# A pair-interaction kernel in fp32: eight of 31 groups of pairs computed with the batch on the partitions, their sums taken by ScalarE

### What does this kernel compute?

```python
# feat_emb (2048, 32, 64), kernel (64, 496, 64), W (256, 496), b (256,), all float32
rows, cols = np.triu_indices(32, k=1)          # 496 pairs of fields
p = feat_emb[:, rows, :]
q = feat_emb[:, cols, :]
pij = jnp.einsum('bpe,dpe,bpd->bp', p, kernel, q)
y = pij @ W.T + b                              # (2048, 256)
```

### What was edited?

Eight groups (fields 8 to 23 against fields 24 to 31) become "batch" groups of four units. In a batch unit TensorE holds 128 batch columns of x still, four blocks of 64 x 32, and streams 512 kernel columns (eight pairs of 64). The result has the batch on the partitions and the pairs and embedding along the free dimension. VectorE multiplies it by x of eight fields in the same layout (`batch_x`), into a ring of three `batch_products`. ScalarE then adds up each pair's 64 products with an activation that has an accumulated output, 16 per unit, 2,048 in the kernel. These groups have no fold on GpSimd and no sum matmuls. At the end of a tile a "turn" slot transposes the 128 x 512 sums by matmuls with an identity into a terms buffer, and ScalarE copies it to SBUF as the fourth bank of pair sums. The batch units are spread among the 92 others: the first after ten, then one per 2.4. Rings of `firsts` and `seconds` go from 6 and 4 to 5 and 3, and the loads of x, its factors and the kernel are in a new order.

```diff
-FIRST_RING = 6
-SECOND_RING = 4
-DMA_RING = 4
+FIRST_RING = 5
+SECOND_RING = 3
+BATCH_RING = 3
...
+PLAIN = [("quad", 1, 0), ("quad", 2, 0), ("quad", 2, 1), ("quad", 3, 0), ("quad", 3, 1), ("quad", 3, 2), ("in", 0, None),
+         ("quad", 4, 0), ("quad", 4, 1), ("quad", 4, 2), ("quad", 4, 3), ("in", 1, None),
+         ("quad", 5, 0), ("quad", 5, 1), ("quad", 5, 2), ("quad", 5, 3), ("quad", 5, 4),
+         ("quad", 6, 0), ("quad", 6, 1), ("in", 2, None), ("quad", 7, 0), ("quad", 7, 1), ("quad", 7, 6)]
+P = len(PLAIN)
+
+
+BATCH_QUADS = (2, 3, 4, 5)
+GROUPS = PLAIN + [("batch", u, pr) for u in BATCH_QUADS for pr in range(2)]
 G = len(GROUPS)
-N = G * GROUP
-FIRST_OF_V = {v: GROUPS.index(("quad", v, 0)) for v in range(1, QUADS)}
+FACTOR_QUADS = (0, 1, 2, 3, 4, 6)
 IN_GROUP = [GROUPS.index(("in", g, None)) for g in range(3)]
+BATCH_UNITS = [(g, i) for g in range(P, G) for i in range(GROUP)]
+TURN = (G, 0)
+
+
+def unit_order():
+
+    order, m = [], 0
+    for n in range(GROUP * P):
+        while m < len(BATCH_UNITS) and n >= BATCH_FROM + BATCH_EVERY * m:
+            order.append(BATCH_UNITS[m])
+            m += 1
+        order.append(divmod(n, GROUP))
+    return order + [TURN]
+
+
+BATCH_FROM, BATCH_EVERY = 10, 2.4
+ORDER = unit_order()
+N = len(ORDER)
+POS = {unit: at for at, unit in enumerate(ORDER)}
...
+KERNEL_LOADS = [1, 2, 3, 2, 3, 4, 4, 6, 6]
+assert sum(KERNEL_LOADS) == G
+KERNEL_AT = {g: COLS * a for a, g in enumerate(KERNEL_ORDER)}
...
+def batch_pairs(g, h):
+
+    _, u, pr = GROUPS[g]
+    return [(4 * u + 2 * pr + h, FIELDS - 8 + e) for e in range(8)]
+
+
...
+            if kind == "batch":
+                out[h, :, at:at + COLS] = np.concatenate([kernel[:, pair_index(i, j), :].T for i, j in batch_pairs(g, h)], axis=1)
+                continue
...
         def home(t, g, i):
 
-            at = G * t + g
-            return (firsts[:, at % FIRST_RING], seconds[:, at % SECOND_RING])[i % 2][:, i // 2, :]
+            if g >= P:
+                return batch_products[:, batch_number(t, g, i) % BATCH_RING]
+            at = P * t + g
+            return (firsts[:, at % FIRST_RING], seconds[:, at % SECOND_RING])[i % 2][:, i // 2, :].rearrange("p (h b) -> p h b", h=2)
 
         def wait_home(eng, t, g, i):
 
-            before = G * t + g - (FIRST_RING, SECOND_RING)[i % 2]
+            if g >= P:
+                if batch_number(t, g, i) >= BATCH_RING:
+                    wait_summed(eng, batch_number(t, g, i) - BATCH_RING)
+                return
+            before = P * t + g - (FIRST_RING, SECOND_RING)[i % 2]
             if before >= 0:
-                if i % 2 and how_folded(*divmod(before, G)):
-                    wait_second_added(eng, *divmod(before, G))
+                if i % 2 and folded(*divmod(before, P)):
+                    wait_fold(eng, *divmod(before, P))
                 else:
-                    eng.wait_ge(rounds_summed, summed(*divmod(before, G)))
+                    eng.wait_ge(rounds_summed, summed(*divmod(before, P)))
 
         def factor(g, i):
 
             kind, a, u = GROUPS[g]
-            return inner_x[:, i] if kind == "in" else quad_x[:, u, i % 2, :].unsqueeze(1).to_broadcast([128, 2, COLS])
+            if kind == "in":
+                return inner_x[:, i]
+            source = batch_x[:, i, :] if kind == "batch" else quad_x[:, FACTOR_QUADS.index(u), i % 2, :]
+            return source.unsqueeze(1).to_broadcast([128, 2, COLS])
...
+                rows = slice(64 * h, 64 * h + 64)
+                x_rows = x_sb[rows, X_SLOTS[t, v][0], pr, :]
                 if not done:
                     wait_slot(n)
                 for q in range(4):
-                    mm = pe.matmul(terms[n % TERM_RING][32 * q:32 * q + 32, h, :],
-                                   k_sb[64 * h:64 * h + 64, at + 32 * q:at + 32 * q + 32],
-                                   x_sb[64 * h:64 * h + 64, x_slot(t, v), pr, :], start=True, stop=True,
+                    if g < P:
+                        at = KERNEL_AT[g] + 128 * i + 32 * q
+                        fixed, moving = k_sb[rows, at:at + 32], x_rows
+                    else:
+                        fixed, moving = x_rows[:, 128 * i + 32 * q:128 * i + 32 * q + 32], k_sb[rows, KERNEL_AT[g]:KERNEL_AT[g] + COLS]
+                    mm = pe.matmul(terms[n % TERM_RING][32 * q:32 * q + 32, h, :], fixed, moving, start=True, stop=True,
                                    tile_position=(64 * h, 32 * q), skip_group_check=True)
                 if done:
                     mm.then_inc(terms_ready, 1)
 
+            def half_turn(t, h, done):
+
+                n = N * t + POS[TURN]
+                if not done:
+                    wait_slot(n)
+                    pe.wait_ge(batch_units_summed, units_summed(False, len(BATCH_UNITS) * (t + 1) - 1))
+                    if SUMMED_BY_POOL:
+                        pe.wait_ge(pool_units_summed, units_summed(True, len(BATCH_UNITS) * (t + 1) - 1))
+                for s in range(GROUP):
+                    for q in range(4):
+                        mm = pe.matmul(terms[n % TERM_RING][32 * q:32 * q + 32, h, 64 * s:64 * s + 64],
+                                       batch_sums[64 * h:64 * h + 64, s, 32 * q:32 * q + 32], ident_sb[64 * h:64 * h + 64, :],
+                                       start=s == 0, stop=True, tile_position=(64 * h, 32 * q), skip_group_check=True)
+                if done:
+                    mm.then_inc(terms_ready, 1)
+
...
             rounds = parts = 0
+            landed = set()
             for t in range(TILES):
-                for g in range(G):
-                    wait_inputs(t, g)
-                    for i in range(GROUP):
-                        if (t, GROUP * g + i) == (0, min(SLOTS)):
-                            pe.wait_ge(consts_landed, 32)
-                        begun = beside(t, g, i)
-                        for what in begun[:1]:
-                            what(0)
-                        half_terms(t, g, i, 1, False)
-                        half_terms(t, g, i, 0, True)
-                        for what in begun[:1]:
-                            what(1)
-                        for what in begun[1:]:
-                            what(0)
-                            what(1)
+                for at, (g, i) in enumerate(ORDER):
+                    if (g, i) == TURN:
+                        half = partial(half_turn, t)
+                    else:
+                        wait_inputs(t, g, i)
+                        half = partial(half_terms, t, g, i)
+                    if (t, at) == (0, min(SLOTS)):
+                        pe.wait_ge(consts_landed, 48)
+                    begun = beside(t, at)
+                    if begun is not None:
+                        begun(0)
+                    half(1, False)
+                    half(0, True)
...
         def _(dve):
             for t in range(TILES):
-                for g in range(G):
-                    wait_factor(dve, t, g)
-                    for i in range(GROUP):
-                        if not by_pool(g, i):
-                            n = N * t + GROUP * g + i
-                            wait_home(dve, t, g, i)
-                            dve.wait_ge(terms_ready, n + 1)
-                            nc.vector.tensor_tensor(home(t, g, i).rearrange("p (h b) -> p h b", h=2),
-                                                    terms[n % TERM_RING][:, :, :], factor(g, i), ALU.mult
-                                                    ).then_inc(products_ready, 1)
+                for at, (g, i) in enumerate(ORDER):
+                    if (g, i) != TURN and not by_pool(g, i):
+                        n = N * t + at
+                        wait_factor(dve, t, g)
+                        wait_home(dve, t, g, i)
+                        dve.wait_ge(terms_ready, n + 1)
+                        nc.vector.tensor_tensor(home(t, g, i), terms[n % TERM_RING][:, :, :], factor(g, i), ALU.mult
+                                                ).then_inc(products_ready, 1)
...
+            def sum_batch_unit(t, m, part):
+
+                g, i = BATCH_UNITS[m]
+                if part == 0:
+                    act.wait_ge(products_ready, products_by(False, t, POS[g, i]))
+                    if t and m == min(set(range(len(BATCH_UNITS))) - set(SUMMED_BY_POOL)):
+                        act.wait_ge(terms_ready, N * (t - 1) + POS[TURN] + 1)
+                for e in range(8):
+                    pair = home(t, g, i)[:, part, EMB * e:EMB * e + EMB]
+                    at = 16 * (g - P) + 8 * part + e
+                    done = nc.scalar.activation(pair, pair, ACT.Copy, accum_out=batch_sums[:, i, at:at + 1])
+                if part == 1:
+                    done.then_inc(batch_units_summed, 1)
...
+            def save_turned(t):
+
+                act.wait_ge(terms_ready, N * t + POS[TURN] + 1)
+                wait_y_read(t, BANKS - 1)
```

(181 more changed lines are left out.)

293 lines of the change are left out of this document (133 added, 160 removed).

### Where does the old version spend its time?

The page is one execution under the profiler, slowest core; times in us unless marked ns, Lnnn a source line. Parts: engine busy times, 40 slices in busy tenths (PEclk is TensorE's granted clock), DMA queues, the critical chain, the costliest instruction groups (busy, mean ns, idle before and its releaser), DMA issues.

```text
span 595.1 us, 22607 instructions
## 1 busy us (share of the span) xinstructions
PE 584.9 (98%) x10576; PEld 307.2 (52%) x10576; DVE 570.4 (96%) x496; ACT 16.1 (3%) x25; POOL 502.9 (85%) x114
## 2 busy tenths in 40 slices
PE   6999999999999999999999999999999999999997
PEld 1345554456456565455545656545555555554551
DVE  4999999999999999999999999999999999999992
ACT  0001000000000000000000000000000000000001
POOL 1979799889996789969999669996999696999780
PEclk9999999999999999999999999999999999999999
DMA  8994600173205150046301542007430325000001
GB/s 336 420 415 201 249 2 2 51 273 108 73 20 214 55 198 3 2 150 225 121 25 39 196 159 93 2 2 265 135 119 2 142 91 180 2 2 20 2 3 37
DMA packets 13485, 68.91 MB, mean 116 GB/s; under 512 B 1616, under 2 KB 1744, under 8 KB 11344
## 3 DMA queue, kind: packets, MB, share of 16 engines
q1 hardware_dynamic: 10512, 56.89, 26.3%
q10 hardware_dynamic: 2880, 10.58, 4.4%
HBM read 65.37 MB, written 2.10 MB: 113 GB/s over the span
## 4 chain that ended last, share of the span: by engine, by line
PE 97%; DMA 1%; ACT 0%; ACTq 0%; issue 0%
PE terms L407 71%; PE sums L429 22%; PE y_ps L494 4%; DMA k_sb<-in_k 1%; PE terms L504 0%; PE y_ps L504 0%; ACT y_sb L658 0%; ACT pair_sums L626 0%; ACT seconds L658 0%; ACTq L637 0%; ACTq L638 0%; ACTq L613 0%; ACTq L657 0%
## 5 line engine op out<-in xcount | busy, mean ns | idle before, releaser
L407 PE MATMUL terms<-x_sb,k_sb 64*32 64x512 f32 x7936 | 575.4, 592 | 5.9 <-DMA k_sb<-in_k 5.7
L602 POOL TENSOR_TENSOR firsts<-firsts,seconds 128x2048 f32<-128x2048 f32 x110 | 502.7, 4593 | 75.7 <-DVE seconds L572 75.1
L407 PEld LDWEIGHTS terms<-x_sb,k_sb 64*32 64x32 f32 x7936 | 237.0, 106 | 222.2 <-issue 120.2
L572 DVE TENSOR_TENSOR firsts<-terms,quad_x 128x1024 f32<-128x1024 f32 x224 | 272.3, 1215 | 8.8 <-PE terms L407 8.0
L429 PE MATMUL sums<-firsts,sel_sb 64*32 64x512 f32 (+1 forms) x1960 | 280.1, 591 | 0.2 <-PE sums L429 0.2
L572 DVE TENSOR_TENSOR seconds<-terms,quad_x 128x1024 f32<-128x1024 f32 x224 | 272.2, 1215 | 3.8 <-PE terms L407 1.3
L429 PEld LDWEIGHTS sums<-firsts,sel_sb 64*32 64x32 f32 (+1 forms) x1960 | 58.9, 105 | 50.4 <-issue 30.8
L494 PE MATMUL y_ps<-pair_sums,wt_sb 64*32 64x512 f32 x432 | 56.2, 590 | 0.0
L429 PE MATMUL sums<-seconds,sel_sb 64*32 64x512 f32 (+1 forms) x208 | 51.7, 590 | 0.0
L572 DVE TENSOR_TENSOR seconds<-terms,inner_x 128x1024 f32<-128x1024 f32 x24 | 29.2, 1218 | 0.4
L572 DVE TENSOR_TENSOR firsts<-terms,inner_x 128x1024 f32<-128x1024 f32 x24 | 29.2, 1215 | 0.0
(11 more groups left out here) (4 smaller groups left out, 0.4 us busy)
## 6 DMA issues: line engine op xcount, KB each, us to landing
inner_x<-in_x_in SPq DMA_DIRECT2D x12, 2048.0 KB, 9.3
x_sb<-in_x SPq DMA_DIRECT2D x32, 512.0 KB, 9.3
quad_x<-in_x_quads SPq DMA_DIRECT2D x28, 512.0 KB, 4.3
k_sb<-in_k ACTq DMA_DIRECT2D x1, 1792.0 KB, 37.0
k_sb<-in_k ACTq DMA_DIRECT2D x1, 1536.0 KB, 30.5
out_y<-y_sb ACTq DMA_DIRECT2D x6, 256.0 KB, 2.0
k_sb<-in_k ACTq DMA_DIRECT2D x1, 1280.0 KB, 25.9
k_sb<-in_k ACTq DMA_DIRECT2D x4, 256.0 KB, 17.9
```

Of the source, the lines that this page charges most:

```text
L407: mm = pe.matmul(terms[n % TERM_RING][32 * q:32 * q + 32, h, :], k_sb[64 * h:64 * h + 64, at + 32 * q:at + 32 * q + 32], x_sb[64 * h:64 * ...
L572: nc.vector.tensor_tensor(home(t, g, i).rearrange("p (h b) -> p h b", h=2), terms[n % TERM_RING][:, :, :], factor(g, i), ALU.mult).then_in ...
L602: nc.gpsimd.tensor_tensor(first, first, second, ALU.add).then_inc(folds_ready, 1)
```

### How fast was the old version?

| quantity | value |
|---|---|
| median of 3 runs | 597.01 us (596.94 to 597.72) |
| profiled execution: time / span | 596.92 us / 595.1 us |
| PE (TensorE matmul) busy | 584.9 us (98%), 10,576 matmuls |
| PEld (weight load) busy | 307.2 us (52%), 10,576 |
| DVE (VectorE) busy | 570.4 us (96%), 496 products |
| ACT (ScalarE) busy | 16.1 us (3%), 25 |
| POOL (GpSimd) busy | 502.9 us (85%), 114 |
| granted TensorE clock | full (1.00) in every stretch |
| longest wait of VectorE on TensorE | 7.5 us, of 8.0 us in four waits |
| chain that ended last | PE 97%: terms 71%, sums 22%, y 4% |

### What happened to the run time?

Change in run time: +0.6%.

| | before | changed |
|---|---|---|
| median | 597.37 us (596.94 to 597.81, 4 runs) | 600.87 us (600.78 to 601.28, 4 runs) |
| ratio | | 1.006, 95% interval 1.0042 to 1.0077: slower by 3.5 us |
| profiled execution: time / span | 596.92 / 595.1 us | 600.78 / 598.8 us |
| TensorE matmuls; busy | 10,576; 584.9 us | 10,320 (256 of them short); 579.0 us |
| VectorE products; busy | 496; 570.4 us | 496; 566.3 us |

What follows compares the result with a forecast made beforehand. VectorE was taken to bound the kernel, its 496 products needing at least 560.5 us. Up to 15 us regained, less 6 us for turns, left 8 to 10 us: forecast 588.5 us, 8 times in 10 between 581 and 603 us.

Steps and rivals of the forecast that it cites:

- all of VectorE's lateness, up to 15 us: Over the run, VectorE needs 576 us, some 15 us above its floor, because it is fed a little late.
- VectorE sets the pace and loses no product: In mid-run, VectorE keeps all 496 products, one per 1.13 us, at least 560.5 us; TensorE falls below that floor.
- TensorE falls from 568 to 541 us, and up to 15 us can come back: Over the run, 512 sum matmuls fewer take 27.5 us off TensorE, so VectorE can regain up to 15 us.
- Four turns, 6 us: At the tile ends, four turns each leave a ring slot without a product: 1 to 2 us each, 6 us.
- Start and tail stay about as they are: Before the first product and after the last one, the times stay about the same.
- The doubt is ScalarE, through its ring of three products: In batch units, each activation may take 240 ns, estimated at 180 to 260 ns; an overrun soon stops VectorE.
- The two prices of an overrun: In batch units, activations of 280 ns would end the kernel near 650 us, and of 255 ns near 603 us.

Runs made afterwards that it cites:

- the changed one without the three costs: Changed kernel with later loads of batch_x and identity, bank copies two slots earlier, and no turn slot (batch sums left out of y): 589.60 us.
- the relief alone: Kernel before, with the sum matmuls of eight spread groups per tile cut from 512 to 16 columns; folds, products and waits kept: 591.48 us.
- the other two edits: Changed kernel with batch_x and identity loads put later and ScalarE's bank copies two slots earlier: 594.46 us, ratio 0.9946.

### Why was the prediction wrong?

**The main cause.** The change took 27.5 us of work from TensorE, but the pace is VectorE's, one product per 1.13 us, and it kept all 496 products. What the relief gives back is small: 6.3 us when it was made alone in the kernel before (597.81 to 591.48 us). What the change adds costs more: with two of its by-products put right and the turn left out, together with the batch sums that it carries, the changed kernel fell from 600.87 to 589.60 us, so they cost 11.3 us. The largest that can be put right without leaving anything out is a copy that stands behind ScalarE's new work. With that copy alone two slots earlier in ScalarE's program the kernel takes 595.07 us, 2.7 us less than the 597.81 us of the kernel before beside it. Of the costs that can be avoided it is the one that turns a gain into a loss. The prediction failed in two steps: it counted all of VectorE's lateness, up to 15 us, as a gain, where about 8 us came back, and it had no term for that copy, which costs about 5 us.

**VectorE sets the pace and loses no product: right.** Products follow at 1.13 us wherever nothing holds them, batch products too.

**"TensorE falls from 568 to 541 us, and up to 15 us can come back": the removed work was right, the term mis-sized.** All of VectorE's lateness was booked as TensorE's load. By the sum's own numbers TensorE's work exceeded VectorE's by only 568 less 560.5, or 7.5 us. Measured: 6.3 us alone, and about 8 us between the kernel before (597.64 us) and the changed one without the three costs (589.60 us). That the excess sets the limit is an argument which fits both; no run varies it. In the 8 us, TensorE's relief isn't told apart from the rest of the change. The remaining lateness doesn't lie in a few waits: with the relief alone VectorE is still 9.9 us late over its run, against 15.3 us, and 8.6 us of it lie in steps late by at most 0.25 us each. Why these remain is open.

**"Four turns, 6 us": about right.** Without them the kernel with the other two edits went from 594.46 to 589.60 us, 4.9 us. Three turns cost 0.84 us each at the tile border; the last delays the end, where y parts wait for its copy: without the turns the end is 1.7 us shorter.

**"Start and tail stay about as they are": wrong.** The end grew by 1.6 us, through the last turn (it is 12.8 us without the turns, 12.9 us before, 14.5 us after). At the start batch_x, 1 MB, and the identity were put ahead in queues that already moved 411 GB/s. TensorE's second kernel load, 512 KB in both kernels, let it go on at 13.82 instead of 11.05 us. VectorE's lateness in the first tile went from 1.9 to 5.4 us, 0.5 us of it at slot 99 and 0.4 us at the turn. Putting the two loads later took 1.3 us off the time, and it moved the gap from the fifth product to the first batch product (2.48 us) instead of closing it.

**"The doubt is ScalarE, through its ring of three products": the price was right, the way it hurts was missed.** An activation costs 241 ns, 3.9 us a unit, as allowed for, and VectorE never waited for that ring. (The two prices of an overrun in the prediction don't fit each other: from 280 to 255 ns its own sum gives 51 us, so 599 and not 603 us; at 241 ns neither applied.) But ScalarE also copies the finished sum banks, in program order. In the second tile the copy of the second bank started at 265.45 us, 4.4 us after TensorE's last matmul for it (261.03 us); in the kernel before, such a copy started 0.1 us after it. TensorE stood for 1.5 us and the next product came 1.4 us late. Two different edits show it: the copy two slots earlier, and half of the activations with the copy in its old place, each took away the gap in all four tiles, and the kernel took 595.07 and 595.15 us. The sum of the prediction had no term for this at all. It asked whether the engine's new work fits in the time, and not what stands behind it in the same program. The Trainium skill, page "VectorE: DVE Perf Modes", section "The TRN2 errata — SBUF-src ops pay a fixed extra latency per instruction", gives ScalarE 224 cycles at 1.2 GHz plus the elements; for 64 elements that works out, as an estimate, at 240 ns, and the measured 241 ns agrees.

**The accounts.** 600.87 us, less 1.3 (loads), less 5.1 (copy, from 599.55 to 594.46 us), less 4.9 (turn), is 589.6 us. The forecast was 588.5 us, 12.4 us less than measured. Of these, 7 us are the relief (15 us booked, 8 us found), 5.1 us the copy and 1.3 us the start, neither of which was in the sum; the turns cost 1.1 us less than booked. So the mis-sized relief is the largest part of the miss in microseconds, and the copy is the avoidable part without which the change would have been faster. That 589.60 us lies near the forecast is chance: that kernel has no turns, and too large a gain stood in the sum against costs left out.

### What carries over to other kernels?

When work is moved to an idle engine, list what that engine already does for others, and put those short jobs ahead of the new ones in its program: here the place of one copy was worth about 5 us. When two engines are both nearly full, expect from relieving one about the difference between their own total works (7.5 us here, 6.3 us measured), not the whole lateness of the other. A load added at the start, when the queues are full, makes something else late: of the two orders tried here, one held up TensorE and the other the first batch product.

### What did the runs show of the hardware?

**A late load can cost twice.** Granted TensorE clock by stretch, the third number from the end (each line: stretch; its length; busy time of PE, PEld, DVE, ACT, POOL, each with its count; PEclk, DMA share, GB/s). The kernel before and, below it, the changed one:

```profile
14.00:17.00 3.00, 2.93 (x48) 0.37 (x32) 3.00 (x3) 0.00 (x0) 3.00 (x1) 1.00 1.04 410
17.00:20.00 3.00, 2.96 (x60) 1.37 (x60) 3.00 (x4) 0.00 (x0) 3.00 (x2) 1.00 1.03 431
```

```profile
14.00:17.00 3.00, 3.00 (x48) 1.02 (x41) 1.81 (x2) 0.00 (x0) 2.98 (x1) 0.69 1.01 416
17.00:20.00 3.00, 3.00 (x56) 1.02 (x48) 2.51 (x3) 0.00 (x0) 0.00 (x0) 0.75 1.03 410
```

After TensorE had stood still for 3.44 us its clock fell to half, 1.2 GHz, for part of the time from 14 to 20 us (the mean of the stretches is 0.69 and 0.75), and 32 matmuls, started from 15.1 to 17.8 us, took up to 1,060 ns instead of 590 ns; in the kernel before it was at 2.4 GHz from 8 to 20 us. That agrees with the Trainium skill, page "TensorE: Matmul & The Clock Gate", section "What's actually happening", which has the clock at half after idleness. It doesn't follow each time, and not by the length of the wait alone: with half of the activations TensorE stood for 3.26 us there and the clock stayed full in the profiled execution, while with the earlier copy it stood for 2.68 us and the clock fell. Of the seven executions of the kernel with the earlier copy, the four with a mean clock of 1.0 took 594.8 to 595.1 us and the three with 0.996 to 0.997 took 596.1 to 596.7 us: some 1.3 us for one dip. All four of the change itself had 0.997, and all five with the later loads had 0.999 or 1.0, so most of the 1.3 us won by those loads may be the clock. This isn't shown, and the mean hides something: PEclk reads 1.00 from the first matmul, yet the first matmuls of every kernel took 1,060 ns as well, those started before 8.0 us in the kernel before, 7.9 us in the change and 10.7 us with the later loads.

**Reading an accumulator overlaps the next activation.** The 2,048 accumulator reads took 188 ns each, but activations started 0.24 us apart all the same. Whether they would start sooner without the read wasn't measured. The spacing is the price, and not one activation's duration: with the earlier copy the mean duration is 263 ns instead of 241 ns, while ScalarE was busy with the activations for 490.2 us, against 489.5 us.
